# Two-layer graph and expert kernel: the expert tiles of every step are placed one phase later in the order of all engines

### What is the reference?

```python
def gnn(x, adj, W, b, alpha):
    deg = adj.sum(axis=-1)
    deg = jnp.where(deg != 0, deg, 1.0)
    r = deg ** (-0.5)
    a_plus = r[:, :, None] * adj * r[:, None, :] + max(alpha, 1e-10) * eye(128)
    h = jnp.einsum('bnm,bmf->bnf', a_plus, x)
    return jnp.einsum('bnf,pf->bnp', h, W) + b

def ffn(x, gamma, beta, Wr, br, W1, b1, W2, b2):   # 8 experts, hidden size 256
    xn = layernorm(x) * gamma + beta
    logits = xn @ Wr + br
    top_vals, top_idx = jax.lax.top_k(logits, 2)
    w_full = scatter(softmax(top_vals), top_idx)
    y = 0
    for e in range(8):
        y += (gelu(xn @ W1[e] + b1[e]) @ W2[e] + b2[e]) * w_full[..., e, None]
    return y

x = x + gnn(layernorm(x), adj, W, b, alpha)
x = x + ffn(layernorm(x), gamma, beta, Wr, br, W1, b1, W2, b2)
```

### What does the change do?

BEGIN from 11 to 12.

```diff
--- before.py
+++ after.py
@@ -56,7 +56,7 @@
     SOON = 4
     PADS = 4
     LEAD = 16
-    BEGIN = 11
+    BEGIN = 12
 
     def full_tiles(n):
 
```

### Where does the old version spend its time?

One profiled execution on the slowest core, in us unless ns is written; L12 is line 12 of the kernel. 1 busy time (PEld: TensorE's weight loads), 2 busy tenths in 40 slices (PEclk: granted clock), 3 DMA queues, 4 the chain that ended last, 5 costly groups with the idle time before them and its releaser, 6 DMA issues. The chain is left out here.

```text
span 553.4 us, 16020 instructions
## 1 busy us (share of the span) xinstructions
PE 480.0 (87%) x3834; PEld 450.4 (81%) x3834; DVE 376.6 (68%) x1912; ACT 388.2 (70%) x1635; POOL 361.2 (65%) x380
## 2 busy tenths in 40 slices
PE   5887667688899898999889999986979999999990
PEld 5756556477899898999789999976979999999980
DVE  3668878886899897897978988777434444444430
ACT  2767767568598887988796988854656766766750
POOL 2614888854878787878878787777764444444441
PEclk9777877779899999999998999999899999999996
DMA  8929543197978989898977959598899888878000
GB/s 232 241 66 239 146 118 113 43 287 228 348 255 299 303 260 357 243 362 246 367 235 263 337 180 354 164 358 279 262 295 289 266 254 258 273 223 265 12 3 7
DMA packets 113060, 129.07 MB, mean 233 GB/s; under 512 B 15730, under 2 KB 75537, under 8 KB 112968
## 3 DMA queue, kind: packets, MB, share of 16 engines
q1 hardware_dynamic: 103120, 110.30, 64.8%
q0 software_dynamic: 9088, 17.60, 9.0%
q10 hardware_dynamic: 760, 0.15, 0.1%
HBM read 105.97 MB, written 23.84 MB: 235 GB/s over the span
## 5 line engine op out<-in xcount | busy, mean ns | idle before, releaser
L446 POOL DMA_INDIRECT out_dram<-o,xj x156 | 154.3, 989 | 98.6 <-DVE o L888 70.6
L606 ACT ACTIVATE h<-H,wj 128x128 f32<-128x128 f32 x512 | 146.5, 371 | 52.1 <-PE H L1063 49.8
L438 POOL DMA_INDIRECT pair_lists<-x1e,row_no x128 | 125.3, 979 | 53.2 <-issue 30.9
L1063 PE MATMUL H<-xjT,wj 128*128 128x128 f32 x1024 | 138.1, 279 | 0.0
L1085 PE MATMUL Y<-wj,h 128*128 128x128 f32 x1024 | 137.2, 277 | 0.0
L1063 PEld LDWEIGHTS H<-xjT,wj 128*128 128x128 f32 x1024 | 127.3, 195 | 0.0
L1085 PEld LDWEIGHTS Y<-wj,h 128*128 128x128 f32 x1024 | 126.4, 194 | 0.5
L885 DVE SCALAR_TENSOR_TENSOR o_part<-Y,xj 128x128 f32<-128x128 f32 x156 | 54.3, 348 | 94.1 <-PE Y L1085 77.8
L572 ACT ACTIVATE squares<-x1e 128x128 f32<-128x128 f32 x128 | 50.6, 404 | 34.6 <-DVE x1e L734 34.6
L899 DVE TENSOR_SCALAR xs_j<-xj 128x128 f32<-128x128 f32 x156 | 46.4, 297 | 28.0 <-DMA xj<-pair_lists 27.8
L1023 PE MATMUL UB<-V,xT 128*128 128x146 f32 x256 | 49.1, 319 | 12.9 <-ACT xT L537 12.9
(11 more groups left out here) (149 smaller groups left out, 769.9 us busy)
## 6 DMA issues: line engine op xcount, KB each, us to landing
wj<-w_table SPq DMA_DIRECT2D x256, 289.0 KB
xj<-pair_lists SPq DMA_DIRECT2D x156, 70.0 KB
xt<-in_x_dram SPq DMA_DIRECT2D x32, 256.0 KB, 5.7
at<-in_adj_dram SPq DMA_DIRECT2D x32, 256.0 KB, 5.8
out_dram<-o,xj POOLq DMA_INDIRECT x156
pair_lists<-x1e,row_no POOLq DMA_INDIRECT x128
pair_lists<-pad_rows SPq DMA_DIRECT2D x29, 70.0 KB, 3.5
W_raw<-in_L_ffn_W_dram SPq DMA_DIRECT2D x1, 1024.0 KB, 8.0
```

Of the source, the lines that this page charges most:

```text
L438: nc.gpsimd.indirect_dma_start(out=lists[:, :], out_offset=bass.IndirectOffsetOnAxis(ap=row_no[:, p, t:t + 1], axis=0), in_=x1e[:, p, t, : ...
L446: nc.gpsimd.indirect_dma_start(out=out_rows, out_offset=bass.IndirectOffsetOnAxis(ap=xj[:, j % NX, TOK:TOK + 1].bitcast(U32), axis=0), in_ ...
L606: last = nc.scalar.activation(h[:, j % 2, i, c, :], H[j % 2][:, n * P:(n + 1) * P], ACT.Gelu, bias=b1_of(j, i, c))
L1063: last = nc.tensor.matmul(H[j % 2][:, n * P:(n + 1) * P], w1_of(j, i, c), xjT[:, j % 2, :], start=True, stop=True)
```

### How long did it take before?

| | us |
|---|---|
| median of 3 runs (lowest to highest) | 556.31 (555.22 to 559.37) |
| profiled execution, own time | 555.11 |
| its span | 553.4 |

### What happened to the run time?

The edit saved 1.3% of the run time.

| | before | after |
|---|---|---|
| median of 4 runs each on the same chip (lowest to highest) | 557.84 us (555.22 to 559.38) | 549.67 us (548.55 to 551.6) |
| ratio, with its 95% interval | | 0.9868 [0.9841, 0.9895] |
| span of the profiled execution | 553.4 us | 548.3 us |

The kernel is 1.3% faster: 7.4 us by the ratio, 8.2 us by the medians. The profiled pair shows 5.1 us of that; the traces are read for those 5.1 us.

A forecast was written before the change was run, and what follows sets the result against it. It took POOL to nearly fill the loop's steps and TensorE to be the limit behind the loop. 4.1 - 2 - 3 gave -0.9 us on 556.3 us, so 555.4 us, between 549.5 and 560.5 us.

The forecast's parts named there:

- Moved jobs behind the loop, 4.1 us less 3 us of waits: Behind the loop: two more jobs cost TensorE 4.1 us, but cover about 3 us of waits around the first row fetch.
- The loop gains 2 us: In the loop: two output scatters leave POOL's order there, counted as 2 us gained; the steps can hardly get shorter.
- The emptied phase gives little back: Start of the woven stage: a step without jobs took about 25.0 us, one with eight jobs 24.6 us.
- the rival named in the prediction: Woven stage: POOL isn't the limit, steps run at TensorE's pace, half of 13.2 us returns, about 549 us; over 1% faster: 0.15.

### Why was the prediction right, and where its sum failed?

The forecast was 555.4 us, between 549.5 and 560.5, most likely no change beyond 1%. Measured were 549.67 us, and a gain of 1.3%, for which the chance given was 0.15. The range held by 0.2 us, and that is luck: the sum had a gain of 0.9 us, and its term for the loop was wrong in size and in cause. With the ratio laid on the 556.3 us that the forecast started from, the time would be 549.0 us, outside the range.

**The main cause.** In the woven stage (the phases in which jobs, tiles of 128 rows for a pair of experts, are worked on beside the graphs, from phase 28 on two to a phase) the kernel runs at the pace of GpSimd (POOL). POOL scatters each step's rows to the lists, makes two powers and scatters the jobs' outputs. After the change it began that stage 6.1 us earlier and needed the same time for it: 255.8 us before and 255.5 us after, from the first row scatter of phase 28 to the last of all. In those 255.8 us POOL of the kernel before was never idle for longer than 0.34 us at a time. What let it begin earlier are the row numbers that VectorE makes for this first scatter. Before, they came at 136.5 us, and POOL had idled 6.49 us for them; after, they came at 129.8 us, 6.7 us earlier, and POOL idled 2.80 us. Half of the 6.7 us is the ranking on TensorE that they are made from, which had two slots of jobs fewer in front of it and was done 3.3 us earlier. The other half is VectorE: before, slots of jobs whose rows had just been requested stood in front of the row numbers, with waits of 2.10 and 2.33 us. One output scatter (1.3 us) also left POOL's order in front of the stall, but it is no part of the lead: while POOL waits for the row numbers, it only makes that wait longer. The program ended 159.9 to 161.7 us after the last row scatter in every kernel of this study, so an earlier last scatter is an earlier end, to within 2 us.

**What shows it.** Ten fills of 0.94 us given to POOL in the changed kernel took its whole gain away (556.0 us). A power of 1.68 us in each step replaced by a copy on POOL, with nothing else moved (the norms are then not right), made the old kernel 2.9% faster (538.3 us). With only the first two steps' jobs later, and all others where they had been, POOL's first scatter came as early as in the changed kernel, and 0.5% was gained; in that kernel one phase holds four slots of jobs, and behind it POOL waited 3.94 us. With only the later steps' jobs moved, so that the phase without jobs stands in the middle of the stage, where POOL has no such stall, nearly all later waits for fetched rows were gone, and the gain was 0.3%. The granted clock is not the cause: a step without jobs took 14.84 us at 0.85 and 14.85 us at 0.73 before, and in the step in which most of the lead was won it was 0.86 before and 0.79 after.

**Where the account is short.** The parts, 0.5% for the start, 0.3% for the middle and nothing for the end, don't add up to 1.3%. The phase with four slots and the fetch waits that came back can both explain why the start alone gave less than the whole, and no run separates them. The timed gain is 7.4 us by the ratio, the profiled pair shows 5.1. Of the difference 1.4 us are seen: the trace of the changed kernel was that much behind at about 101 us, before its order differs at all. Measured again beside the experiments, in other sessions, the old kernel had medians of 555.9 us (25 runs) and 555.5 us (23 runs), not 557.8; against these the gain would be some 6 us.

**Moved jobs behind the loop, 4.1 us less 3 us of waits: not contradicted.** The distance from the last row scatter to the end grew by 1.3 us (160.4 to 161.7), where 1.1 had been forecast. But in kernels that moved no job behind the loop it was 160.4 to 161.6 us, and with the last two jobs moved and nothing else 159.9, so the agreement shows little. That last kernel took 556.08 us, no difference: the moved jobs cost nothing that could be measured.

**The loop gains 2 us: this is the step that failed.** The last row scatter came 6.4 us earlier. The 2 us were put down to two output scatters that leave POOL's order. With just that change of POOL's order, and the jobs left alone, nothing was gained (ratio 1.0012 [0.9989, 1.0034]): POOL waited for row numbers instead, 6.37 us at the first scatter and 1.85 and 1.12 us at two later ones. The prediction saw that POOL was nearly saturated and concluded that the steps could hardly get shorter. By POOL's marks that held. It didn't ask when the saturated stretch begins.

**"The emptied phase gives little back": wrong.** It rested on a window of 25.0 us that was taken for a step without jobs. The window had been cut at that length and held more than one and a half steps. Between two rankings such a step takes 14.84 us, 3.7 us a phase, against 6.2 us for a phase with two slots (247.4 us for 40 of them). By this estimate the emptied phase is 2.5 us shorter, and it stands in the one place where POOL still had time to gain.

**With the fetch waits gone, half of TensorE's 13.2 us of waits for VectorE comes back: the rival named in the prediction, right in its time (549 us) and wrong in its reason.** The fetch waits fell from 11.9 to 0.5 us between 190 and 385 us, but TensorE's waits for VectorE stayed (13.2 and 14.0 us). A wait for POOL's power, 12.1 us, took their place. For four steps, from phase 31 to 47, TensorE did run ahead, at 23.2 to 24.0 us a step (two of them together 46.60 us, 46.47 busy); from there to phase 63 it had caught up with POOL and the steps took 24.8 to 25.4 us.

The Trainium skill (Perfetto Trace Analysis, Identifying the Most-Contended Engine) says to take the engine with the highest occupancy as the bottleneck. Here it doesn't hold: POOL's share is the lowest of all, 65 to 66% of the span and 79% of the woven stage, where TensorE has 93%, and POOL sets the pace. The same page (Optimization Strategy) says to follow the gaps of one regime's engine to what ends them, and by that this trace gives the cause: in the woven stage of the kernel before, from ranking to ranking, POOL's idle time of some 52 us in 247 is 42 us of gaps of 0.3 us between its DMA instructions, 3 us of such gaps that ended with a job's output, and only about 8 us of waits for the row numbers and the variances, of which 6.49 stand in one place.

**Open.** Whether the 1.61 us wait behind the loop is the next limit there was not tried, nor what the start of the change gives with neither a phase of four slots nor the old fetch waits behind it.

### What carries over to other kernels?

In a pipeline of static orders, find the engine whose real waits are nearly nil through a stage, whatever its share over the whole span, and look at what holds it just before it becomes saturated. Time won there can reach the end: here 6.1 us at the start of the stage were 6.4 at its last scatter and 5.1 at the end of the program. Time won for the other engines later (11.4 us of fetch waits) was turned into another wait. An instruction that needs data just requested should not stand in front of one that feeds the pacing engine. Work taken from the pacing engine helps only where that engine isn't waiting, and only until another engine is the limit. Cut windows at the program's own marks, such as a step's ranking, and never at round numbers, before calling one a step.

### What did the runs show of the hardware that was not expected?

An indirect scatter of 128 rows costs GpSimd 0.98 to 0.99 us recorded on average (0.95 to 1.07 for most) and then 0.30 us of gap before the next, 1.26 to 1.29 us together; 74 + 71 such gaps make 42 us of the woven stage before, none of them in the busy share. On GpSimd a power of 128x8 values takes 1.68 us and one of 128x16 takes 2.94 us, where a copy of the same 128x8 values takes 0.2 us.
